# Loops over the four groups written out, and attention scores issued two heads at a time

**Trace summary.** One profiled execution on the slowest core, in us unless ns is written; L12 is line 12 of the kernel. 1 busy time (PEld: TensorE's weight loads), 2 busy tenths in 40 slices (PEclk: granted clock), 3 DMA queues, 4 the chain that ended last, 5 costly groups with the idle time before them and its releaser, 6 DMA issues.

```text
span 1167.2 us, 23680 instructions
## 1 busy us (share of the span) xinstructions
PE 1089.4 (93%) x7288; PEld 836.8 (72%) x7288; DVE 704.8 (60%) x2722; ACT 574.8 (49%) x1567; POOL 386.4 (33%) x515
## 2 busy tenths in 40 slices
PE   4999898989999999999899899899987999999997
PEld 2556465657899999986567567567666877788786
DVE  2687777885232324246765765755775675867755
ACT  3788686974444443447564555554641323223221
POOL 2677585865500001004543532532464100000000
PEclk8599898999999999999899899989998999999999
DMA  7000000001000000000000000400000000000000
GB/s 251 18 2 10 1 30 1 0 1 64 1 1 0 0 0 1 1 1 10 2 1 2 10 0 0 192 0 0 1 2 1 1 10 0 0 9 0 10 2 10
DMA packets 10015, 18.81 MB, mean 16 GB/s; under 512 B 2512, under 2 KB 7632, under 8 KB 9168
## 3 DMA queue, kind: packets, MB, share of 16 engines
q1 hardware_dynamic: 9936, 17.91, 4.3%
HBM read 16.86 MB, written 1.05 MB: 15 GB/s over the span
## 4 chain that ended last, share of the span: by engine, by line
PE 79%; DVE 12%; issue 5%; POOL 1%; ACT 1%; DVEq 1%; DMA 1%; SPq 0%; ACTq 0%; POOLq 0%
PE bank L692 12%; PE bank L794 11%; PE bank L705 9%; PE bank L597 8%; PE bank L598 8%; PE bank L599 7%; PE bank L730 4%; PE bank L856 4%; PE bank L761 3%; PE bank L648 3%; PE bank L722 2%; PE bank L861 2%; DVE acc L1329 2%; DVE p L1226 1%; DVE xn L1094 1%
## 5 line engine op out<-in xcount | busy, mean ns | idle before, releaser
L486 POOL TENSOR_TENSOR p<-p,rden 128x512 f32<-128x512 f32 (+2 forms) x384 | 257.1, 690 | 271.3 <-DVE rden L1218 271.2
L958 ACT ACTIVATE p<-p,nmax 128x256 f32<-128x256 f32 (+1 forms) x512 | 240.8, 474 | 67.9 <-DVE nmax L1226 67.4
L1329 DVE SCALAR_TENSOR_TENSOR acc<-bank,combine,acc 128x128 f32<-128x128 f32 x384 | 108.0, 344 | 166.8 <-PE bank L794 124.2
L1226 DVE CUSTOM_DVE_ANT_0 p<-bank,mask 128x256 f32<-128x256 f32 (+1 forms) x512 | 175.9, 380 | 12.4 <-issue 12.2
L705 PE MATMUL bank<-ident,p 128*128 128x128 f32 x896 | 160.7, 300 | 4.6 <-issue 3.0
L1041 ACT ACTIVATE silu<-bank 128x512 f32<-128x512 f32 x108 | 64.3, 599 | 184.3 <-PE bank L599 182.5
L705 PEld LDWEIGHTS bank<-ident,p 128*128 128x128 f32 x896 | 98.2, 146 | 67.4 <-issue 47.7
L794 PEld LDWEIGHTS bank<-w,hidden 128*128 128x128 f32 x1152 | 134.0, 192 | 2.7
L794 PE MATMUL bank<-w,hidden 128*128 128x128 f32 x1152 | 134.2, 275 | 0.0
L1008 ACT ACTIVATE hidden<-bank 128x512 f32<-128x512 f32 x144 | 84.2, 599 | 98.3 <-PE bank L599 91.1
L692 PE MATMUL bank<-k,q 64*128 64x128 f32 (+1 forms) x512 | 123.3, 363 | 4.4 <-DVE nmax L1226 4.1
(11 more groups left out here) (154 smaller groups left out, 1766.5 us busy)
## 6 DMA issues: line engine op xcount, KB each, us to landing
w<-in_w SPq DMA_DIRECT2D x2, 2304.0 KB, 13.1
ctxT<-in_ctxT SPq DMA_DIRECT2D x8, 256.0 KB, 3.4
wgate<-in_wgate SPq DMA_DIRECT2D x1, 1728.0 KB, 8.5
wup<-in_wup SPq DMA_DIRECT2D x1, 1728.0 KB, 12.3
wdown<-in_wdown SPq DMA_DIRECT2D x1, 1728.0 KB, 15.9
wqkv<-in_wqkv SPq DMA_DIRECT2D x1, 1536.0 KB, 6.1
out<-resid SPq DMA_DIRECT2D x4, 256.0 KB, 2.3
resid<-in_x SPq DMA_DIRECT2D x1, 768.0 KB, 7.5
```

The lines of the kernel that those rows point to most:

```text
L486: ins = pool.tensor_tensor(pn, pn, inv, ALU.mult)
L958: act.activation(pn, pn, ACT.Exp, bias=nmax[:, n % ITEMS, qt:qt + 1], scale=-1.0, accum_out=den[:, n % ITEMS, qt:qt + 1]).then_inc(s.exped, 1)
L1226: ins = dve.tensor_tensor_reduce(att.p[:, n % att.pbuf, lo:lo + wd], src[:, lo:lo + wd], mask, -1.0, -2 * NEG, ALU.add, ALU.min, accum_out ...
L1329: ins = dve.scalar_tensor_tensor(out=acc[:, t, :], in0=bank[b][:, t * D:(t + 1) * D], scalar=combine[:, t, out - 1:out], in1=acc[:, t, :], ...
```

**Old kernel.**

| what | value |
|---|---|
| time, median of 3 | 1172.62 us (1170.22 to 1179.11) |
| the profiled execution: time, span | 1168.99 us, 1167.2 us |
| granted TensorE clock, mean | 0.954 |
| TensorE matmuls busy | 1089.4 us, 93% |
| TensorE weight loads busy | 836.8 us, 72% |
| VectorE busy | 704.8 us, 60% |
| ScalarE busy | 574.8 us, 49% |
| GpSimd busy | 386.4 us, 33% |
| instructions in the trace | 23680 |
| chain of waits: TensorE, VectorE, "issue" | 79%, 12%, 5% |

**Reference program.**

```python
# layer 0
x = x + tanh(g_xattn[0]) * attention0(layernorm(x), ctx, mask)      # 16 heads of 8, mask from an input
x = x + tanh(g_ffn[0])   * moe0(layernorm(x))                       # shared + 8 experts of 512, top 2
# layer 1
x = x + tanh(g_xattn[1]) * attention1(layernorm(x), ctx, lens)      # 16 heads of 64, causal and padding mask
x = x + tanh(g_ffn[1])   * moe1(layernorm(x))                       # shared + 16 experts of 176, grouped top 4

# both attentions
scores = einsum('bhqd,bhkd->bhqk', Q, K) / sqrt(HD)
probs  = softmax(where(allowed, scores, NEG))
out    = einsum('bhqk,bhkd->bhqd', probs, V) @ W_o + b_o
```

**Change tried.**

`FIRST`, the value that every stage semaphore starts from, becomes 0, and the instructions that raised them to 1 go. Every hardware loop over groups becomes a Python loop, so that all four passes of all stages are written out on every engine, every wait compares with a constant and every address is fixed. On TensorE `scores`, called every step, becomes `score_pair`, called every second step: it computes two items, each in its own bank, alternating between them. In the first attention it stands ahead of the transposes of its step, in the second behind them.

```diff
-FIRST = 1
+FIRST = 0
...
     def for_groups(eng, s, nxt, body):
-        with eng.Fori(0, GROUPS - 1) as it:
+        for it in range(GROUPS - 1):
             body(it, (s, it + 1))
         body(GROUPS - 1, None if nxt is None else (nxt, 0))
...
         for step in range(HEAD):
             step_of(0, step, DONE, None)
-        with eng.Fori(0, GROUPS - 1) as it:
+        for it in range(GROUPS - 1):
             for step in range(HEAD, DONE):
                 step_of(it, step, DONE, (att.s, it + 1))
...
-        for one in phase_sems:
-            if not one.name.startswith("attn0"):
-                pool.sem_inc(one, FIRST)
...
-            def scores(it, n):
-                b, h = att.place(n)
-                out = bank[n % SCORE_BANKS]
+            def score_pair(it, n):
                 group = it + n // ITEMS
...
                 if not (isinstance(it, int) and it == 0 and n < SCORE_BANKS):
-                    pe.wait_ge(s.masked, FIRST + it * ITEMS + n - SCORE_BANKS + 1)
+                    pe.wait_ge(s.masked, FIRST + it * ITEMS + n - SCORE_BANKS + 2)
                 for qt, (lo, wd) in enumerate(att.cols):
+                    for i in range(2):
+                        b, h = att.place(n + i)
+                        out = bank[(n + i) % SCORE_BANKS]
+                        tok = b * SEQ + qt * P
...
+                        ins = pe.matmul(out[:, lo:lo + wd], q, k, start=True, stop=True)
+                        if qt == len(att.cols) - 1:
+                            ins.then_inc(s.scores, 1)
...
             def step_of(it, step, items, ahead):
-                if step < items:
-                    scores(it, step)
+                if att is att0 and step < items and step % 2 == 0:
+                    score_pair(it, step)
                 if 0 <= step - att.lag < items:
                     turn(it, step - att.lag)
+                if att is att1 and step < items and step % 2 == 0:
+                    score_pair(it, step)
...
-            x = resid[:, bass.ds(it * TILES, TILES), :]
+            x = resid[:, it * TILES:(it + 1) * TILES, :]
```

More of the change, by code:

```diff
@@ L402, in ctx_of @@
         def ctx_of(it):
-            return a["ctxT"][:, bass.ds(it * GROUP, GROUP)]
+            return a["ctxT"][:, it * GROUP:(it + 1) * GROUP]
         def load_ctx(att, it, n_proj):
@@ L432, in _ @@
             sp.dma_start(dst, a[name]).then_inc(bias1_in, 16)
-        with sp.Fori(1, GROUPS) as it:
+        for it in range(1, GROUPS):
             load_ctx(att0, it, len(att0.units))
@@ L443, in _ @@
         f0 = sems["ffn0"]
-        with sp.Fori(0, GROUPS) as it:
+        for it in range(GROUPS):
             load_ctx(att1, it, len(att1.units))
@@ L450, in _ @@
         out_v = a["out"].rearrange("(t p) d -> p t d", p=P)
-        with sp.Fori(0, GROUPS) as it:
+        for it in range(GROUPS):
             sp.wait_ge(sems["ffn1"].group_done, FIRST + it + 1)
-            sp.dma_start(out_v[:, bass.ds(it * TILES, TILES), :],
-                         resid[:, bass.ds(it * TILES, TILES), :]).then_inc(stored, 16)
+            sp.dma_start(out_v[:, it * TILES:(it + 1) * TILES, :],
+                         resid[:, it * TILES:(it + 1) * TILES, :]).then_inc(stored, 16)
         sp.wait_ge(stored, 16 * GROUPS)
@@ L533, in ln_ahead @@
         def ln_ahead(s, nxt):
-            with pool.Fori(1, GROUPS - 1) as it:
+            for it in range(1, GROUPS - 1):
                 ln(s, it + 1)
@@ L679, in scores @@
                 if not (isinstance(it, int) and it == 0 and n < SCORE_BANKS):
-                    pe.wait_ge(s.masked, FIRST + it * ITEMS + n - SCORE_BANKS + 1)
+                    pe.wait_ge(s.masked, FIRST + it * ITEMS + n - SCORE_BANKS + 2)
                 for qt, (lo, wd) in enumerate(att.cols):
[L683 to L693, removed]
+                    for i in range(2):
+                        b, h = att.place(n + i)
+                        out = bank[(n + i) % SCORE_BANKS]
+                        tok = b * SEQ + qt * P
+                        if att is att0:
+                            r = slice(32 * (h % QUAD), 32 * (h % QUAD) + 32)
+                            q = qs0[r, h // QUAD, tok:tok + P]
+                            k = ks0[r, h // QUAD, b * SEQ:b * SEQ + wd]
+                        else:
+                            r = slice(HD1 * (h % 2), HD1 * (h % 2) + HD1)
+                            q = q1[r, h // 2, tok:tok + P]
+                            k = k1[r, h // 2, b * SEQ:b * SEQ + wd]
+                        ins = pe.matmul(out[:, lo:lo + wd], q, k, start=True, stop=True)
+                        if qt == len(att.cols) - 1:
+                            ins.then_inc(s.scores, 1)
             def turn(it, n):
@@ L884, in ffn1 @@
             for_groups(pe, s, nxt, body)
-        for one in phase_sems:
-            if one.name.startswith("attn0"):
-                pe.sem_inc(one, FIRST)
         pe.wait_ge(first_in, 16 * 7)
```

**Estimate beforehand.** TensorE was taken to bound the kernel nearly everywhere. Gains of 34 (second attention's pairing), 4 (first attention's pairing), 4, 7 and 3 us (loops) sum to 52: 1172.6 - 52 = 1121 us, range 1090 to 1152.

**Outcome.** Run time went down by 6.3%.

The changed kernel takes 1101.41 us (median), the kernel before 1175.09 in the runs beside it. The ratio is 0.9367, with a 95% interval of 0.9325 to 0.9409: 6.3% faster. The prediction was 1121 us, with a range of 1090 to 1152. Three of the four runs of the changed kernel lie between 1099.69 and 1101.71 us; the fourth, at a granted clock of 0.555, took 1603.24 us, and it and one run of 1170.95 us in the first experiment are left out of the ratios.

The account below looks back on a forecast made before the run.

Parts of the forecast that it names:

- the sized example: Last feed-forward part: line 861 alternates array halves at 1.16 us a set, against 1.96 for line 856's equally wide full-height sets.
- the factor 0.6: Alternating halves cut time to about 0.6; for the second attention's scores 0.39 us an item, 50 us in all.
- Alternating halves overlap: Products alternating between lower and upper 64 rows of the array overlap, to about 0.6 of the time.
- I count 34 us: Second attention: of 50 us from pairing scores, 34 arrive, because a pair must wait until VectorE has masked both banks.
- the lockstep of both banks: Second attention: a pair fills both score banks and waits for VectorE to mask both; 16 us were taken off.
- VectorE, already at 0.78, keeps most of it: 4 us: First attention: scores cost 69.6 us, 0.54 each, but VectorE's 0.78 lets pairing gain only 4 us.
- The loops: Gains from removing loop turns: first attention 4 us, second nothing, last part 7, first feed-forward part 3.
- TensorE waits 9.5 us for line 1411, four times, which I read as those turns: Last feed-forward part: these waits were put down to loop turns, for a gain of 7 us.
- those 7 us: Last feed-forward part: gain forecast from removing the loop turns read into TensorE's 9.5 us of waits for line 1411.
- longer code brings no stops of its own: Whole kernel: the straight-line last pass shows no such stops, so longer code should bring none; no cost counted.
- The way to the other side: Both attentions: score matmuls do not overlap, lockstep adds some 0.4 us a pair; 1210 us, chance of slower 0.05.

Follow-up runs that it names:

- the first experiment: All passes written out with FIRST = 0, scores still one item a step, against the kernel before: 1157.66 us, ratio 0.9868.

**Why the prediction was right, and which of its terms were not.**

The time and its direction were right: 1121 us forecast, 1101.4 measured. The main cause is the pairing of scores in the second attention. With the pairing alone, loops kept, the kernel took 1114.6 us, with the written-out passes alone 1157.7, against 1171.7 before. With the passes written out and only the second attention paired it took 1112.0, so this one pairing is worth 45.7 of the 70.3 us between 1171.7 and 1101.4.

**The scores of two heads overlap because they lie in different rows of the array.** This was right, and the sized example was the right one to look at. When both heads read the same 64 rows, so that the odd heads' scores are not computed at all, with the same waits and the same number of instructions, a pair took 1.50 us in place of 0.86 and the kernel 1131.9 us in place of 1101.4. The prediction took the factor 0.6 from the last feed-forward part, where alternating halves already stand. The overlap alone gave 0.59 (104.6 us of TensorE on the same rows to 62.1 on two halves); with what two items issued together save, the scores came to 0.50 (from 123.3).

**"Alternating halves overlap" names a condition that is not needed.** With the pair issued item by item, both products of the first head and then both of the second, the kernel took 1102.7 us and a pair still 0.86. In both kernels nothing else stands between the two heads' products; in the kernel before transposes do, and there a head's scores took 0.85 us each.

**"I count 34 us" for the second attention was too small; it gave 49.6.** Two terms were mis-sized. The scores' busy time fell by 61.2 us, not by 50. And the lockstep of both banks, for which 16 us were taken off, cost 11.5: TensorE's idle time ahead of the scores rose from 4.4 to 15.9 us. The prediction had no term for issuing two items as one block, without overlap. With both heads on the same rows the scores' busy time was 104.6 us, 18.7 below the 123.3 before; the overlap took the other 42.5, less than the 50 forecast. Fewer changes of the array's shape are a part of that missing term. With no overlap the stage took 342.0 us against 356.2 with single items, 14.2 us, of which the granted clock, 0.97 against 0.95, may hold a part; the overlap then took it to 309.5, another 32.5.

**"VectorE, already at 0.78, keeps most of it: 4 us" was the weakest step.** The first attention gave 15.3 us: 4.0 with the written-out passes alone and 11.3 more with the pairing, of which some 4.5 are overlap (with both heads on the same 32 rows the stage took 245.4 us). VectorE's share of busy time, 0.74 over the whole stage, did not mean that it set the pace at every step; TensorE's scores fell from 69.6 to 36.9 us, its waiting ahead of them rose from 17.0 to 30.6, and about a third of the 32.7 us, 11.3, passed through.

**The loops.** 14 us were forecast in all, and the whole kernel bears that out: the written-out passes took it from 1171.7 to 1157.7 us with single items and from 1114.6 to 1101.4 with pairs. But the places were wrong, so the sum was right by luck. In the first attention 4 us were forecast and 4.0 came, in a stage where single traces scatter as much. In the second nothing was forecast; 2.9 came with the written-out passes alone and 5.3 on top of the pairing (314.8 to 309.5), where TensorE's waits for a row maximum at the two turns fell from 3.2 us each to 1.5. In lockstep it has less work queued to cover a stop of VectorE. About 2 us came ahead of the first score. For the feed-forward parts 3 and 7 us were forecast; 0.1 came in the first, and 0.5 to 2.4 in the last, by which two traces are compared. "TensorE waits 9.5 us for line 1411, four times, which I read as those turns" was a misreading. The four waits are there after the change too, 9.2 us. One of them, 4.4 us before and 4.5 after, is at the start of the part; the other three are 1.6 to 1.7 us each and are routing on VectorE. What went is the 2.2 us of waiting for line 1100 in the same row. The timeline of VectorE in the kernel before, ahead of one of them:

```profile
934.51 1.22 DVE L1119 TENSOR_TENSOR above<-score 128x1024 bf16<-128x1024 f32 x1
935.65 1.22 DVE L1120 TENSOR_TENSOR equal<-score 128x1024 bf16<-128x1024 f32 x1
936.90 1.23 DVE L1121 TENSOR_TENSOR equal<-equal,before 128x1024 bf16<-128x1024 bf16 x1
938.16 0.69 DVE L1122 TENSOR_TENSOR above<-above,equal 128x1024 bf16<-128x1024 bf16 x1
938.89 1.22 DVE L1123 TENSOR_REDUCE rank<-above 128x64 f32<-128x1024 bf16 x1
940.35 1.88 DVE L1411 TENSOR_TENSOR hidden<-silu,bank 128x512 f32<-128x512 f32 x3 [0.24 <-DVE rank L1123]
```

Five operations rank the 16 experts, 5.6 us in a row, and the gated products stand behind them in the same queue. Their rows stand in the trace of the kernel before; read ahead of the sum, they would have kept those 7 us out of it. That longer code brings no stops of its own was right: the first feed-forward part took 237.0 and 236.9 us.

**The way to the other side**, products that do not overlap and a lockstep that costs, 1210 us, was wrong in its sign even without overlap: with no overlap in the second attention that stage was still 14.2 us shorter than with single items.

**What to carry to other kernels.**

Products that use part of TensorE's rows should be issued next to others that use other rows (here each wrote its own bank, and no run tried one bank for both). Which of the two orders they stand in did not matter here; with transposes between them there was no overlap. Collect products of one shape into one block where buffers allow, because each change of shape costs a gap even where nothing overlaps. Before a wait is put down to a loop's turn, look at what its releaser was doing: a cause that repeats once a pass need not be the loop.

**What the hardware showed that was not expected.**

- Products issued first, second, third and fourth on rows A, A, B, B ran like A, B, A, B: eight records in 0.86 us either way. The Trainium skill's page "TensorE: Matmul & The Clock Gate", section The mechanism, describes weight loads for other rows being pulled ahead of matmuls in flight, but matmuls starting strictly in the order of issue. The first half agrees with the trace: the second weight load of a pair starts while its first product is in flight, 0.012 us after it. The second does not: for A, A, B, B the second matmul to start in the records comes 0.013 us after the first, which can't be the next one on A, since with both items on A the starts lay 0.1 to 0.2 us apart. In all 64 pairs of the second attention the 128-column products of both items also start before the 256-column product of the first. The measurement decides, if the engine got the products in the order of the program text; the trace does not show that order.
- A change between 128x128, 64x128 and 128x64 left the weight loader idle for 0.17 us, or 0.33 us where 256-column products stood before it, with no releaser. Each of the 253 changes in the second attention of the changed kernel had a gap of at least 0.13 us. Two blocks of scores without overlap took 1.70 us apart and 1.50 together.
- The same code of the first attention took 252.2 us at a mean granted clock of 0.88 and 247.9 at 0.98, and with the pair issued item by item this stage took 237.2 us against 240.9 alternated, both at 0.89. So single traces of this stage can't tell apart things that differ by less than some 4 us.
